# Turning a chunk's row sums with transposes and adding their four groups on VectorE

### Which function is being tuned?

```python
def _L0_gnn_ref(input, A, h0, y):               # input: layernorm(x), 5000 x 128
    adj = A * (y @ y.T)                         # "m" in the kernel
    row_l1 = jnp.maximum(jnp.sum(jnp.abs(adj), axis=1, keepdims=True), EPS)
    adj = adj / row_l1
    support = adj @ input
    return (1.0 - AL) * support + AL * h0
...
# used by the second graph step, but gathered in the same loop of the kernel:
neighbor_edge_features = jnp.einsum('ij,ji->i', adj, edge_features)[:, None]   # both are adj there
```

### What does the change do?

The four products with `groups` (a 128 x 2 matrix of ones that picks the rows) become four transposes of 128 x 128, which fill the whole bank `misc`. VectorE gets one more instruction, which adds the four groups into `sums`; the rest of its chain reads `sums` in place of `misc`. The copy of the edge sums moves from the end of that chain to its middle. The one instruction in the first chunk that made `groups` is gone.

```diff
-    groups = sb("groups", [P, 2])
+    sums = sb("sums", [P, TB, 2])
...
                 if mid and s == 3:
                     j = k - 1
                     wait(pe, abs_copied, k)
                     wait(pe, posn_read, j)
-                    if j == 0:
-                        pe.wait_ge(groups_made, 1)
-                    for t in range(TB):
-                        last = pe.matmul(misc[:, 2 * t:2 * t + 2], absum[:, t * P:(t + 1) * P], groups[:],
-                                         start=True, stop=True)
-                    last.then_inc(rowsum_made, 1)
+                    transposes(lambda t: absum[:, t * P:(t + 1) * P], rowsum_made)
                 if mid and s == 7:
                     j = k - 1
-                    wait(pe, rl_chain, 3 * j + 1)
+                    wait(pe, rl_chain, 4 * j + 1)
...
-                if k == 0 and s == 30:
-                    dve.wait_ge(consts_set, 1)
-                    dve.tensor_reduce(groups[:], ident[:].rearrange("p (g c) -> p c g", c=32)[:, 0:2, :], AX.X, ALU.add
-                                      ).then_inc(groups_made, 1)
...
                 if mid and s == 4:
                     j = k - 1
                     wait(dve, rowsum_made, j + 1)
-                    dve.tensor_scalar(rl[:], misc[:, 0:2 * TB].rearrange("p (t c) -> p t c", c=2)[:, :, 0], L1_EPS, None, ALU.max).then_inc(rl_chain, 1)
-                    wait(dve, rl_chain, 3 * j + 1)
+                    wait(dve, cols_made, j)
+                    dve.tensor_reduce(sums[:], misc[:].rearrange("p (t g c) -> p t c g", t=TB, c=32)[:, :, 0:2, :],
+                                      AX.X, ALU.add).then_inc(rl_chain, 1)
+                    wait(dve, rl_chain, 4 * j + 1)
+                    dve.tensor_scalar(rl[:], sums[:, :, 0], L1_EPS, None, ALU.max).then_inc(rl_chain, 1)
+                    dve.tensor_copy(redge[:, j * TB:(j + 1) * TB], sums[:, :, 1]).then_inc(cols_made, 1)
+                    wait(dve, rl_chain, 4 * j + 2)
                     dve.reciprocal(rinv[:], rl[:]).then_inc(rl_chain, 1)
-                    wait(dve, rl_chain, 3 * j + 2)
+                    wait(dve, rl_chain, 4 * j + 3)
                     dve.tensor_scalar(rinv[:], rinv[:], 1.0 - ALPHA, None, ALU.mult).then_inc(rl_chain, 1)
-                    sums = misc[:, 0:2 * TB].rearrange("p (t c) -> p t c", c=2)
-                    dve.tensor_copy(redge[:, j * TB:(j + 1) * TB], sums[:, :, 1]).then_inc(cols_made, 1)
```

More of the change, by code:

```diff
@@ L332, in bass_two_layer_gnn_moe_kernel @@
     edges_read, redge_chain = sem("edges_read"), sem("redge_chain")
-    cols_added, cols_made, groups_made = sem("cols_added"), sem("cols_made"), sem("groups_made")
+    cols_added, cols_made = sem("cols_added"), sem("cols_made")
     abs_copied = sem("abs_copied")
@@ L1669, in a_iteration @@
                     wait(dve, S["mid_chain"], 4 * j + 1)
-                    wait(dve, rl_chain, 3 * j + 3)
+                    wait(dve, rl_chain, 4 * j + 4)
                     wait(dve, S["agg_turned"], j + 1)
```

### What did one profiled run look like?

How to read it: one execution, slowest core, us unless ns; L and a number is a source line. 1 busy time by engine, 2 the same in 40 slices (tenths; PEclk the granted TensorE clock), 3 DMA queues, 4 the chain that set the end, 5 groups by cost and what they waited for, 6 DMA issues and landing times.

```text
span 1406.8 us, 20911 instructions
## 1 busy us (share of the span) xinstructions
PE 1294.1 (92%) x6560; PEld 818.7 (58%) x6560; DVE 922.4 (66%) x2683; ACT 645.5 (46%) x1175; POOL 426.3 (30%) x427
## 2 busy tenths in 40 slices
PE   5899999999999999999989999999998999988950
PEld 2344445454545454554778998466666666766840
DVE  7776877777686877777542232877776777854323
ACT  3445444443434444343444554665555555543420
POOL 2102020202020202021365554302322333267772
PEclk9999999999999999999999999999999999999985
DMA  9798998889898979798559993789897988846846
GB/s 311 244 355 296 363 352 333 284 318 318 288 347 269 361 252 357 252 335 267 203 175 406 334 303 117 287 291 314 316 317 270 323 316 311 271 124 181 246 135 226
DMA packets 120974, 399.76 MB, mean 284 GB/s; under 512 B 19920, under 2 KB 51170, under 8 KB 91552
## 3 DMA queue, kind: packets, MB, share of 16 engines
q1 hardware_dynamic: 80512, 339.66, 69.1%
q10 hardware_dynamic: 28288, 34.98, 7.1%
q0 software_dynamic: 12064, 23.80, 4.6%
HBM read 346.44 MB, written 56.89 MB: 287 GB/s over the span
## 4 chain that ended last, share of the span: by engine, by line
PE 26%; DVE 11%; issue 8%; POOL 5%; DMA 2%; ACT 2%; POOLq 0%; SPq 0%; DVEq 0%; ACTq 0%
PE d L896 6%; POOL y_scratch L1882 3%; DVE adj_over_wb L398 3%; PE u L963 2%; PE agg L963 2%; PE u L880 2%; PE agg L968 1%; POOL rows_scratch L1873 1%; PE u L968 1%; PE agg L970 1%; PE agg L969 1%; PE u L970 1%; PE u L969 1%; PE u L882 1%; PE u L881 1%
## 5 line engine op out<-in xcount | busy, mean ns | idle before, releaser
L787 PE MATMUL agg<-m,xn 128*128 128x512 f32 (+1 forms) x800 | 402.8, 586 | 0.0
L1117 ACT ACTIVATE mabs<-m 128x512 f32<-128x512 f32 (+1 forms) x400 | 239.7, 617 | 309.4 <-DVE m L1635 208.6
L1635 DVE TENSOR_TENSOR m<-s,ring 128x512 f32<-128x512 f32 (+1 forms) x400 | 268.8, 675 | 149.0 <-PE s L763 128.1
L763 PE MATMUL s<-ymov,ysta 128*128 128x512 f32 (+1 forms) x400 | 263.3, 659 | 24.8 <-DVE m L1635 15.8
L1873 POOL DMA_INDIRECT rows_scratch<-xrow,idx x160 | 170.1, 1063 | 295.6 <-DVE xrow L1361 104.0
L787 PEld LDWEIGHTS agg<-m,xn 128*128 128x128 f32 x800 | 151.9, 190 | 68.5 <-issue 48.1
L1882 POOL DMA_INDIRECT y_scratch<-yo,ids x144 | 142.2, 987 | 83.5 <-issue 52.0
L763 PEld LDWEIGHTS s<-ymov,ysta 128*128 128x128 f32 x400 | 76.0, 190 | 153.7 <-issue 95.2
L398 DVE TENSOR_TENSOR adj_over_wb<-ring,adj_over_wb 128x512 fp32r<-128x512 f32 (+1 forms) x216 | 138.9, 673 | 34.5 <-ACT adj_over_wb L1220 32.1
L1220 ACT CAST adj_over_wb<-ring 128x512 fp32r<-128x512 f32 (+1 forms) x216 | 125.8, 607 | 52.4 <-PE agg L970 26.3
L1859 POOL TENSOR_TENSOR rstd<-vareps,mhalf 128x4 f32<-128x4 f32 x30 | 38.6, 1286 | 365.7 <-DVE vareps L1273 365.7
(11 more groups left out here) (278 smaller groups left out, 2270.3 us busy)
## 6 DMA issues: line engine op xcount, KB each, us to landing
ring<-in_adj_in SPq DMA_DIRECT2D x180, 1024.0 KB, 6.0
ring<-in_adj_out SPq DMA_DIRECT2D x30, 1024.0 KB, 7.8
rows_scratch<-yo ACTq DMA_DIRECT2D x81, 260.0 KB, 7.2
wb<-blob_scratch SPq DMA_DIRECT2D x24, 834.0 KB
stage<-in_adj_out SPq DMA_DIRECT2D x19, 1024.0 KB, 9.4
ring<-in_adj_in SPq DMA_DIRECT2D x20, 784.0 KB, 5.2
wb_more<-blob_scratch SPq DMA_DIRECT2D x15, 834.0 KB
xt<-rows_scratch SPq DMA_DIRECT2D x60, 130.0 KB, 4.1
```

Of the source, the lines that this page charges most:

```text
L763: pe.matmul(sbank[s % 2][:, 0:width(k)], ysta[:, s * P:(s + 1) * P], ymov[:, k % 2, 0:width(k)], start=True, stop=True).then_inc(s_made, 1)
L787: pe.matmul(abank[:, 0:n], xn[:, b, :], m[:, b % M_BUFS, 0:n], start=b == 0, stop=b == NB - 1).then_inc(S["agg_blocks"], 1)
L1117: act.activation(mabs[:, b % ABS_BUFS, 0:width(k)], m[:, b % M_BUFS, 0:width(k)], ACT.Abs).then_inc(abs_made, 1)
L1635: dve.tensor_tensor(m[:, s % M_BUFS, 0:width(k)], sbank[s % 2][:, 0:width(k)], slot_part(LOAD_AT[k, l, False][0], s % LB, width(k)), ALU.m ...
```

### How fast was the old version?

| | before |
|---|---|
| time of the runs | 1412.28 us (1408.93 to 1416.52) |
| span of the profiled execution | 1406.8 us |
| TensorE (PE) busy | 1294.1 us, 92% |
| VectorE (DVE) busy | 922.4 us, 66% |
| ScalarE (ACT) busy | 645.5 us, 46% |
| chunk from 289 to 357 us: PE, DVE, ACT busy | 67.41, 51.64, 28.54 of 68.00 us |
| the same chunk: granted TensorE clock, DMA share | 1.00, 0.87 |

### What was predicted before the run?

The prediction took TensorE to bound the first loop: ten chunk ends at about 0.46 us give 4.6 us, less about 1 us for VectorE, leaving some 3.5 to 4 us and 1408.3 us, range 1402 to 1414.

### What happened to the run time?

The kernel needs nearly the same time, 0.33% less.

The changed kernel took 1405.9 us (median of 20 runs, 1400.99 to 1409.27), and the kernel before 1410.49 us beside it (1403.82 to 1425.56). The ratio is 0.9967, with a 95% interval of 0.9953 to 0.9981. That is 0.33% or about 4.65 us less (1410.49 x 0.0033), between 2.7 and 6.6 us. The gain is small, clear of noise, and under half a per cent.

What follows compares the result with a forecast made beforehand.

Steps and rivals of the forecast that it cites:

- TensorE bounds the loop: First loop: TensorE sets the pace, so what leaves its list should leave the time, as long as VectorE can follow.
- The size of the slot's gain: TensorE between an agg product and the next s at a chunk's end: 1.67 us becomes 1.21 us, about 0.46 us less.
- Ten chunk ends give back 4.6 us: First loop: about 0.46 us of TensorE's time comes back at each of ten chunk ends, 4.6 us together.
- VectorE pays 0.25 us, and about 1 us of the gain is lost in the loop: First loop, each chunk: the added reduction with its wait costs VectorE 0.25 us; about 1 us is taken off the gain.
- The strongest way to the other side: Steps with edge products: VectorE sets the pace, every later m comes 0.25 us later in ten chunks; about 1415 us, no own chance.
- The second loop is not touched: Second loop: the change does nothing there, so no gain or loss was counted for it.

### Why was the prediction right?

The main cause: through most of the first loop TensorE sets the pace, and the four transposes take 0.46 us less of its time at a chunk's end than the four fp32 products did (1.21 us against 1.67 us from the agg product ahead to the next s). Five chunks in the middle of the loop, measured between ScalarE's copies of the sums into `absum`, which mark a chunk's end, became 2.30 us shorter: 338.08 us where they had taken 340.38 us. The kernel went from 1410.49 to 1405.9 us, a ratio of 0.9967 (0.9953 to 0.9981).

The forecast was 1408.3 us within 1402 to 1414 us, and most likely a move of under half a per cent. It held a gain of 3.5 to 4 us, and 4.65 us were measured. Of the 2.4 us between 1408.3 and 1405.9 us, 1.8 us come from the old kernel's own time: 1412.28 us in the three runs that the forecast started from, 1410.49 us in twenty. The range held the old time as well, so it says little that the new one lies in it; the mechanism is borne out by the length of the chunks.

- *TensorE bounds the loop.* This held in the middle of the loop. With the transposes alone and VectorE's list as before, five chunks in the middle of the loop went from 340.38 to 338.08 us, as with the whole change. With VectorE's new list alone (the transposes written as ordinary products) they took 340.37 us. TensorE waited for VectorE for 1.2 us of that stretch, before and after.
- *The size of the slot's gain, read from four like transposes elsewhere in the same trace.* This held to the hundredth: 0.46 us forecast and measured. It worked because the rows compared stood in the same place, between an agg and an s product, so starts could be subtracted. The durations would have misled: they overlap, and 0.95 us against 0.60 us makes only 0.35 us.
- *Ten chunk ends give back 4.6 us.* This did not hold for all ten, as the paragraphs below the list show. That 4.6 us lies so near the measured 4.65 us (2.7 to 6.6) is in part luck.
- *VectorE pays 0.25 us, and about 1 us of the gain is lost in the loop.* This was the mis-sized term. The reduction with the wait behind it took 0.23 us, as estimated, and VectorE's chain, the small instructions that turn the sums into reciprocals, became 0.18 us longer (from 0.56 to 0.74 us where its end met no wait for s). That it is not 0.23 us comes from the copy of the edge sums, which now stands inside a wait; with the copy put back at the end the chain took 0.79 us. But in the middle of the loop nothing of it reached the time: with three more reductions the chain took 1.03 us and five chunks 338.10 us. Only behind the ninth chunk did it arrive, with about 0.2 us in place of the 1 us taken off.
- *The strongest way to the other side, VectorE sets the pace in the steps with edge products.* The prediction took it that VectorE runs there without a pause. It did pause: ahead of the chain it stood idle for 0.74 us until an s came, and the saving shows as the fall of this pause to 0.28 us. An m is first needed two steps later, and the one right after the chain ended 0.62 us before that. In the middle of the loop the rival fell by the run with three more reductions; in the last chunk it is right.
- *The second loop is not touched.* From the last copy of `absum` to the end of the span it took 729.6 us before (1406.8 - 677.18) and 730.2 us after (1404.9 - 674.71), in one execution each. The other four kernels took 731.8 to 734.8 us there, so this stretch scatters by more than the whole gain and shows nothing either way.

Where did the ten savings go? From the third to the ninth copy of `absum`, six chunks, each arrived: 409.54 us before and 409.53 us with the turns as products, against 406.76 to 406.79 us in the four kernels with transposes, 0.46 us a chunk.

Behind the ninth chunk a part arrived. The chunk that follows is the last, with 392 columns in place of 512, and a step of it takes TensorE 0.84 us in place of 1.09 us. No slack is left there: the s product that needs the m behind VectorE's chain started 0.05 us after that m had ended, in the kernel before (628.09 us) as in the changed one (625.61 us), and in the changed one TensorE stood idle for it:

```profile
628.14 0.45 PE L763 MATMUL s<-ymov,ysta 128*128 128x392 f32 x1
```

```profile
625.66 0.45 PE L763 MATMUL s<-ymov,ysta 128*128 128x392 f32 x1 [0.17 <-DVE m L1626]
```

From the ninth to the tenth copy it took 54.22 us before and 53.97 us after, 0.25 us less. With TensorE's list given, this stretch follows the length of VectorE's chain in it:

| kernel | VectorE's chain there | ninth to tenth copy |
|---|---|---|
| before | 0.63 us | 54.22 us |
| changed, the transposes written as products | 0.79 us | 54.37 us |
| transposes, VectorE's list as before | 0.63 us | 53.79 us |
| changed | 0.80 us | 53.97 us |
| changed, the copy back at the chain's end | 0.86 us | 54.02 us |
| changed, three more reductions | 1.08 us | 54.26 us |

From the first copy to the second nothing arrived: 60.95 us before and 61.62 us after. VectorE waited there for a load of the adjacency into `ring`, 0.60 us before and 1.69 us after, and TensorE behind it for m, with no wait shown before and 1.17 us after. The other three kernels with transposes show the same (1.56 to 1.73 us and 1.03 to 1.20 us); the one with the turns as products waited 0.84 and 0.32 us. That the loads set the pace there is how these waits read; no run changed the loads. From the second copy to the third it took 71.16 us before and 70.66 us after, but 72.18 to 73.21 us in the other three kernels with transposes, again with longer waits of VectorE for `ring`.

The rows of the forty new turns show a mean of 273 ns, while four of them together take 0.60 us and add 0.75 us between their neighbours (1.21 us, less the 0.46 us that lie between the starts of an agg product and the next s with nothing in between). The Trainium skill, in "TensorE: Matmul & The Clock Gate", Part 4: PE-mode transpose, gives about 275 ns for a 128x128 bf16 transpose in one kernel's context. The trace has 273 ns for fp32, close to that, and shows that this is no price to multiply by four where they follow each other.

What stays open: from the first copy of `absum` to the tenth the traced executions differ by 2.86 us (595.87 and 593.01 us), and where the rest of the measured 4.65 us lies, if it is more than scatter, the traces do not show. Nor did a run separate whether a transpose is cheaper because it has one recorded pass and a product two, or because a pass of it is cheaper.

### What carries over to other kernels?

On an engine that sets the pace, price a small piece of work by the distance between the starts of its neighbours, not by its duration, and look for the same instruction already standing in a like place elsewhere in the trace. A narrow fp32 product is not cheap for being narrow: where it only moves or gathers data, turn it with a plain transpose and leave the addition to an engine with slack. Whether an engine that runs without a pause costs time is decided by when its result is first needed, so follow the wait in the code and not the next row in the timeline, and do it for each stretch of the loop: the slack here was 0.62 us in the middle of the loop and none in the narrower last chunk. A saving that is counted once a chunk has to be looked for in every chunk, the first and the last above all.

### What did the runs show of the hardware that was not expected?

- Four fp32 products of 128 stationary columns against 2 moving columns took as long in the slot as four against 128 (a kernel with the transposes written as ordinary fp32 products against the identity): 1.67 us in both, with eight recorded passes in both. The rows of the view by shape, from 75 to 690 us, of the kernel before and of the changed one (busy us, mean ns, idle before):

```profile
L810 PE MATMUL misc<-groups,term 128*128 128x2 f32 x80 | 9.5, 241 | 0.0
```

```profile
L692 PE MATMUL misc<-ident,term 128*128 128x128 f32 x40 | 6.0, 273 | 0.0
```

- A plain transpose of fp32 is recorded as one pass, a product of two fp32 operands as two, so the changed kernel has half the records. (The s products, whose operands are of the type fp32r, are recorded as one.) Half the passes did not halve the slot. With nothing in between, 359.24 - 358.78 = 0.46 us lie between the starts of an agg product and the next s in the kernel before:

```profile
358.78 1.02 PE L787 MATMUL agg<-m,xn 128*128 128x512 f32 x2
359.24 0.79 PE L763 MATMUL s<-ymov,ysta 128*128 128x512 f32 x1
```

  Over that, eight passes added 1.21 us and four transposes 0.75 us. If a pass of either kind costs the same, this makes about (1.21 - 0.75) / 4 = 0.115 us a pass, an estimate, and some 0.3 us that do not depend on their number.
- VectorE instructions with no wait between them overlap. Three reductions of 0.18 us each took 0.38 us together and lengthened the chain by 0.28 us. A copy with no wait before it started about 0.07 us after the instruction ahead, where an instruction that waits for the one ahead started about 0.2 us after it.
